# Expert outputs weighed on the way out of PSUM and added into one row per token by the scattering DMA

**Profiler page.** The page is one execution under the profiler, slowest core; times in us unless marked ns, Lnnn a source line. Parts: engine busy times, 40 slices in busy tenths (PEclk is TensorE's granted clock), DMA queues, the critical chain, the costliest instruction groups (busy, mean ns, idle before and its releaser), DMA issues.

```text
span 164.7 us, 3423 instructions
## 1 busy us (share of the span) xinstructions
PE 150.7 (91%) x1153; PEld 140.7 (85%) x1153; DVE 110.1 (67%) x288; ACT 90.0 (55%) x156; POOL 84.6 (51%) x107
## 2 busy tenths in 40 slices
PE   7888999898599999999999999999999999999650
PEld 6876888897499999999999999999999999988440
DVE  5658789867947666776667575757577663226873
ACT  7386222025365575666766676557666654324770
POOL 7900000057710577777777777777777774630000
PEclk9999999879999999999999999999999999999995
DMA  4899999301110011211112211111212211108952
GB/s 106 293 389 321 409 343 340 135 16 48 48 32 0 24 50 57 55 52 48 52 48 55 53 56 48 50 52 48 47 51 52 48 48 36 48 32 231 301 174 64
DMA packets 14337, 17.93 MB, mean 109 GB/s; under 512 B 1712, under 2 KB 10032, under 8 KB 14320
## 3 DMA queue, kind: packets, MB, share of 16 engines
q1 hardware_dynamic: 11888, 12.72, 23.9%
q0 software_dynamic: 2432, 4.99, 11.3%
HBM read 13.11 MB, written 4.59 MB: 107 GB/s over the span
## 4 chain that ended last, share of the span: by engine, by line
PE 60%; DMA 5%; DVE 3%; issue 2%; POOL 1%; SPq 1%; ACT 0%; DVEq 0%; POOLq 0%
PE p_y L623 17%; PE p_gate L517 6%; PE p_up L519 5%; PE p_up L518 5%; PE p_up L517 5%; PE p_gate L518 5%; PE p_gate L519 5%; DMA pair_in<-pair_rows 3%; PE p_y L633 3%; PE p_x L574 2%; DVE acc L1060 1%; DMA pair_rows<-y_row,dst_row 1%; PE p_h L586 1%; PE p_s L606 1%; POOL pair_rows L440 1%
## 5 line engine op out<-in xcount | busy, mean ns | idle before, releaser
L433 POOL DMA_INDIRECT slot_in<-mod_rows,src_row x38 | 38.9, 1023 | 37.2 <-DVE dst_row L1014 25.9
L736 ACT ACTIVATE silu<-p_gate 128x512 f32<-128x512 f32 x54 | 32.1, 596 | 42.2 <-PE p_gate L519 39.7
L1022 DVE TENSOR_TENSOR hidden<-silu,p_up 128x512 f32<-128x512 f32 x54 | 37.1, 686 | 25.7 <-PE p_up L519 15.1
L440 POOL DMA_INDIRECT pair_rows<-y_row,dst_row x38 | 38.3, 1009 | 23.0 <-ACT y_row L749 12.5
L1036 DVE TENSOR_TENSOR staged<-raw,staged 128x256 fp32r<-128x256 f32 x88 | 31.6, 421 | 15.8 <-ACT staged L729 15.0
L623 PE MATMUL p_y<-wt_down,hidden 128*128 x256 | 31.2, 275 | 0.0
L623 PEld LDWEIGHTS p_y<-wt_down,hidden 128*128 128x128 f32 x256 | 29.9, 192 | 0.1
L729 ACT ACTIVATE staged<-raw 128x1024 fp32r x22 | 23.3, 1057 | 1.8 <-issue 0.6
L517 PE MATMUL p_gate<-xt_hi,staged 128*128 128x256 f32 x64 | 19.3, 302 | 0.6
L519 PE MATMUL p_up<-xt_lo,staged 128*128 128x256 f32 x64 | 18.1, 283 | 0.0
L517 PE MATMUL p_up<-xt_hi,staged 128*128 128x256 f32 x64 | 18.1, 283 | 0.0
(11 more groups left out here) (194 smaller groups left out, 245.2 us busy)
## 6 DMA issues: line engine op xcount, KB each, us to landing
raw<-weights SPq DMA_DIRECT2D x8, 512.0 KB, 7.7
pair_in<-pair_rows SPq DMA_DIRECT2D x8, 256.0 KB, 5.5
wt_down<-weights SPq DMA_DIRECT2D x1, 1792.0 KB, 15.3
x_sb<-x_t SPq DMA_DIRECT2D x4, 256.0 KB, 5.4
mod_rows<-rows SPq DMA_DIRECT2D x2, 512.0 KB, 10.3
out<-acc SPq DMA_DIRECT2D x3, 256.0 KB, 3.4
slot_in<-mod_rows,src_row POOLq DMA_INDIRECT x38, 2.7
pair_rows<-y_row,dst_row POOLq DMA_INDIRECT x38, 2.3
```

Source lines behind the costliest of these rows:

```text
L433: nc.gpsimd.indirect_dma_start(slot_in[:, j % SLOT_RING, :], None, mod_rows[:, :], bass.IndirectOffsetOnAxis(src_row[:, m:m + 1], 0)).then ...
L440: nc.gpsimd.indirect_dma_start(pair_rows[:, :], bass.IndirectOffsetOnAxis(dst_row[:, m:m + 1], 0), y_row[:, r % Y_RING * 2 + n, :], None). ...
L736: nc.scalar.activation(silu[:, h % 2, :], p_gate[h % 2][:, :], ACT.Silu).then_inc(silu_ready, 1)
L1022: nc.vector.tensor_tensor(hidden[:, h % HIDDEN_RING, :], silu[:, h % 2, :], p_up[h % 2][:, :], ALU.mult)\
```

**Timings so far.**

| what | value |
|---|---|
| time, median of 3 runs | 167.09 us (166.82 to 167.19) |
| the profiled execution's own time | 166.48 us |
| its span | 164.7 us |
| TensorE (PE) busy | 150.7 us, 91% |
| VectorE (DVE) busy | 110.1 us, 67% |
| ScalarE (ACT) busy | 90.0 us, 55% |
| GpSimd (POOL) busy | 84.6 us, 51%, of it 77.2 us in 76 indirect DMAs |
| granted TensorE clock, mean | 0.979 |

**Task.**

```python
x1 = conditioned(x)                      # 2048 tokens of 128; a 128x128 linear layer per batch row of 256 tokens
out = swiglu(x1, shared)                 # 128 -> 512 -> 128 for every token
probs = softmax(x1 @ router_w.T)         # 7 experts
top_vals, top_idx = top_k(probs, 2)
top_vals = top_vals / (top_vals.sum(-1) + 1e-09)
for e in range(7):
    routed += combine[:, e:e + 1] * swiglu(x1, routed[e])   # combine holds the two weights of a token
return x + out + routed
```

**Change tried.** Each token's two routing weights are stored in two more columns of the row in DRAM that the gather reads, and arrive with it. VectorE picks the one that belongs to the slot (a slot of a second choice takes the second weight, one of a first choice the first; an empty slot any of them). The copy out of PSUM multiplies by it. The scatter adds into a table with one row for each token, filled with x beforehand by a DMA within DRAM; empty slots go to 256 spare rows. GpSimd starts a round's scatter only once that of the round before has landed. Four transfers read the table back and one add for each block follows. Eleven shared units instead of ten stand ahead of the routed rounds, the weights are computed after the second shared unit, and the rows for the gathers are stored after that.

```diff
@@
-GATHER_LEAD = 8
+GATHER_LEAD = 4
...
-    FRONT = 10
+    FRONT = 11
...
-        mod_rows = nc.dram_tensor("mod_rows", (TOKENS, H), F32, kind="Internal").ap()
-        pair_rows = nc.dram_tensor("pair_rows", (PAIRS + SLOTS, H), F32, kind="Internal").ap()
+        mod_rows = nc.dram_tensor("mod_rows", (TOKENS, H + TOP_K), F32, kind="Internal").ap()
+        routed_rows = nc.dram_tensor("routed_rows", (TOKENS + 2 * P, H), F32, kind="Internal").ap()
...
+        weight = rows[:, :, H:H + TOP_K].rearrange("p t k -> p k t")
...
-        COUNT_AFTER, CODES_AFTER, STAGE_AFTER, SLOTS_AFTER = 2, 6, 7, 8
+        COUNT_AFTER, CODES_AFTER, STAGE_AFTER, SLOTS_AFTER = 2, 6, 7, 9
...
-        COMBINE_AFTER = {LAST_UNIT - 3: 0, LAST_UNIT - 2: 1, LAST_UNIT - 1: 2}
+        COMBINE_AFTER = {LAST_UNIT - 1: [0, 1], LAST_UNIT: [2]}
...
@@ sync
-                if e == 1:
-                    sp.dma_start(acc[:, :, :], x.rearrange("(t p) h -> p t h", p=P)).then_inc(residual_in, 16)
             row_view = mod_rows.rearrange("(t p) h -> p t h", p=P)
+            rows_taken(sp, TILES - 1)
+            sp.wait_ge(weights_ready, 1)
             for first in range(0, TILES, TILES // 2):
-                rows_taken(sp, first + TILES // 2 - 1)
                 tiles = slice(first, first + TILES // 2)
-                sp.dma_start(row_view[:, tiles, :], rows[:, tiles, 0:H]).then_inc(rows_stored, 16)
+                sp.dma_start(row_view[:, tiles, :], rows[:, tiles, 0:H + TOP_K]).then_inc(rows_stored, 16)
+            sp.dma_start(routed_rows[0:TOKENS, :].rearrange("(p t) h -> p (t h)", p=P),
+                         x.rearrange("(p t) h -> p (t h)", p=P)).then_inc(residual_in, 16)
+            sp.dma_start(routed_rows[TOKENS:TOKENS + 2 * P, :], x[0:2 * P, :]).then_inc(residual_in, 16)
...
             for b in range(BLOCKS):
-                for k in range(TOP_K):
-                    sp.dma_start(pair_in[k][:, block_tiles(b), :], pair_view[k, :, block_tiles(b), :])\
-                        .then_inc(pairs_in[b][k], 16)
+                sp.dma_start(routed_in[:, block_tiles(b), :], routed_view[:, block_tiles(b), :])\
+                    .then_inc(routed_loaded[b], 16)
...
@@ gpsimd
-            def scatter(j):
-                r, n, m = WORK[j]
+            def scatter(r):
                 pool.wait_ge(y_taken, r + 1)
-                nc.gpsimd.indirect_dma_start(
-                    pair_rows[:, :], bass.IndirectOffsetOnAxis(dst_row[:, m:m + 1], 0),
-                    y_row[:, r % Y_RING * 2 + n, :], None).then_inc(y_scattered[r % Y_RING][n], 16)
+                if r >= 1:
+                    for n in range(len(TILES_OF[r - 1])):
+                        pool.wait_ge(y_scattered[(r - 1) % Y_RING][n], 16 * (uses(r - 1, n) + 1))
+                for n, m in enumerate(TILES_OF[r]):
+                    nc.gpsimd.indirect_dma_start(
+                        routed_rows[:, :], bass.IndirectOffsetOnAxis(dst_row[:, m:m + 1], 0),
+                        y_row[:, r % Y_RING * 2 + n, :], None, compute_op=ALU.add)\
+                        .then_inc(y_scattered[r % Y_RING][n], 16)
...
-            for j in range(SLOT_TILES):
-                gather(j)
-                if j >= GATHER_LEAD:
-                    scatter(j - GATHER_LEAD)
-            for j in range(SLOT_TILES - GATHER_LEAD, SLOT_TILES):
-                scatter(j)
+            for r in range(ROUTED + GATHER_LEAD):
+                if r == GATHER_LEAD:
+                    pool.wait_ge(dst_ready, 1)
+                    pool.wait_ge(residual_in, 16 * 2)
+                if r < ROUTED:
+                    for n in range(len(TILES_OF[r])):
+                        gather(FIRST_WORK[r] + n)
+                if r >= GATHER_LEAD:
+                    scatter(r - GATHER_LEAD)
...
@@ scalar
-                nc.scalar.activation(y_row[:, at:at + 2, :], p_y[:, 0:2 * H].rearrange("p (n h) -> p n h", h=H),
-                                     ACT.Copy).then_inc(y_taken, 1)
-
-            def weigh(b, k):
-                if b == 0:
-                    act.wait_ge(weights_ready, 1)
-                act.wait_ge(pairs_in[b][k], 16)
-                for t in range(b * BLOCK_TILES, (b + 1) * BLOCK_TILES):
-                    nc.scalar.activation(pair_in[k][:, t, :], pair_in[k][:, t, :], ACT.Copy,
-                                         scale=weight[:, k, t:t + 1]).then_inc(weighed, 1)
+                act.wait_ge(slot_weight_ready, FIRST_WORK[r] + 2)
+                for n, m in enumerate(TILES_OF[r]):
+                    taken = nc.scalar.activation(y_row[:, r % Y_RING * 2 + n, :], p_y[:, n * H:(n + 1) * H], ACT.Copy,
+                                                 scale=slot_weight[:, m:m + 1])
+                taken.then_inc(y_taken, 1)
...
@@ vector
+            def weigh_slots(r):
+                if r == 0:
+                    dve.wait_ge(cap_ready, 1)
+                for n, m in enumerate(TILES_OF[r]):
+                    j = FIRST_WORK[r] + n
+                    dve.wait_ge(slot_loaded[j % SLOT_RING], 16 * (j // SLOT_RING + 1))
+                    nc.vector.scalar_tensor_tensor(
+                        slot_weight[:, m:m + 1], slot_in[:, j % SLOT_RING, H:H + 1], first_cap[:, m:m + 1],
+                        slot_in[:, j % SLOT_RING, H + 1:H + 2], ALU.min, ALU.max).then_inc(slot_weight_ready, 1)
...
-            def shared_add(b):
+            def take_shared(b):
                 dve.wait_ge(s_y_summed, b + 1)
-                if b == 0:
-                    dve.wait_ge(residual_in, 16)
-                nc.vector.tensor_tensor(acc[:, block_tiles(b), :], acc[:, block_tiles(b), :],
-                                        p_s[:, :].rearrange("p (t h) -> p t h", h=H), ALU.add).then_inc(s_added, 1)
+                nc.vector.tensor_copy(acc[:, block_tiles(b), :], p_s[:, :].rearrange("p (t h) -> p t h", h=H))\
+                    .then_inc(s_taken, 1)
...
             def combine(b):
-                added = add_seconds(b)
-                after(marked(added[-1]))
-                add_firsts(b).then_inc(combined, 1)
+                dve.wait_ge(s_taken, b + 1)
+                dve.wait_ge(routed_loaded[b], 16)
+                nc.vector.tensor_tensor(acc[:, block_tiles(b), :], acc[:, block_tiles(b), :],
+                                        routed_in[:, block_tiles(b), :], ALU.add).then_inc(combined, 1)
...
+                if (kind, n) == ("S", 1):
+                    weigh_choices()
                 if (kind, n) == ("S", STAGE_AFTER):
-                    weigh_choices()
```

More of the change, by code:

```diff
@@ L149, in adaln_moe @@
         scale = sb("scale", [P, TILES])
-        weight = sb("weight", [P, TOP_K, TILES])
         picked = sb("picked", [P, TILES + 1, E], F16)
@@ L169, in adaln_moe @@
         second = sb("second", [P, SLOT_TILES])
-        pair_row = sb("pair_row", [P, SLOT_TILES])
+        first_cap = sb("first_cap", [P, SLOT_TILES])
+        token_row = sb("token_row", [P, SLOT_TILES])
         pair_int = sb("pair_int", [P, SLOT_TILES], I32)
@@ L184, in adaln_moe @@
         wt_down = sb("wt_down", [P, E + 1, CHUNKS * H])
-        slot_in = sb("slot_in", [P, SLOT_RING, H])
+        slot_in = sb("slot_in", [P, SLOT_RING, H + TOP_K])
+        slot_weight = sb("slot_weight", [P, SLOT_TILES])
         xt_hi = sb("xt_hi", [P, 2, 2 * P], F32R)
@@ L194, in adaln_moe @@
         acc = sb("acc", [P, TILES, H])
-        pair_in = [sb(f"pair_in{k}", [P, TILES, H]) for k in range(TOP_K)]
+        routed_in = sb("routed_in", [P, TILES, H])
         p_gate = [psum(f"p_gate{k}", [P, N]) for k in range(2)]
@@ L223, in adaln_moe @@
         y_scattered = [[sem(f"y_scattered{q}_{n}") for n in range(2)] for q in range(Y_RING)]
-        pairs_in = [[sem(f"pairs_in{b}_{k}") for k in range(TOP_K)] for b in range(BLOCKS)]
+        routed_loaded = [sem(f"routed_loaded{b}") for b in range(BLOCKS)]
         out_stored = sem("out_stored")
@@ L255, in adaln_moe @@
         codes_summed = sem("codes_summed")
-        routing_ready = sem("routing_ready")
+        src_ready = sem("src_ready")
+        dst_ready = sem("dst_ready")
+        cap_ready = sem("cap_ready")
+        slot_weight_ready = sem("slot_weight_ready")
         weights_ready = sem("weights_ready")
@@ L276, in adaln_moe @@
         s_y_summed = sem("s_y_summed")
-        s_added = sem("s_added")
-        weighed = sem("weighed")
+        s_taken = sem("s_taken")
         combined = sem("combined")
         block = ctx.enter_context(nc.Block())
-        COUNT_AFTER, CODES_AFTER, STAGE_AFTER, SLOTS_AFTER = 2, 6, 7, 8
+        COUNT_AFTER, CODES_AFTER, STAGE_AFTER, SLOTS_AFTER = 2, 6, 7, 9
         TURN_AFTER = {("S", 1): 1, ("S", 7): 2, ("P", MIDDLE): 3}
-        COMBINE_AFTER = {LAST_UNIT - 3: 0, LAST_UNIT - 2: 1, LAST_UNIT - 1: 2}
+        COMBINE_AFTER = {LAST_UNIT - 1: [0, 1], LAST_UNIT: [2]}
         BY_VECTOR = [3, 5]
@@ L353, in _ @@
                     sp.wait_ge(y_scattered[r % Y_RING][n], 16 * uses(r, n))
```

(80 more changed lines are left out.)

**Forecast.** TensorE was taken to bound the routed rounds, with GpSimd nearly as full, then a closing chain. Front zero in sum, loop waits mostly hidden, tail 1.2 us shorter: 165.9 us, range 163.0 to 171.5.

**After the run.** New time over old: 1.178, so slower.

The changed kernel takes 196.37 us (median; 194.72 to 196.92 over ten executions), the kernel before, on the same chips, 166.95 us. The ratio is 1.178 with a 95% interval of 1.173 to 1.184: 29 us slower. The profiled execution has a span of 196.2 us, against 164.7 before; it took 197.97 us, 1.6 above the median, so about 2 of the 31.5 us between the two spans are its own. Executions of one kernel fall into a faster and a slower state, a per cent or two apart, so where a comparison of medians is close the lowest time of a kernel's runs is given beside it.

The account below looks back on a forecast made before the run.

Parts of the forecast that it names:

- GpSimd is nearly as full as TensorE: Routed rounds: gathers and scatters, 1.26 us each, cost GpSimd 4.4 us a round; TensorE needs about 4.5.
- A scatter keeps its 0.96 us and 0.30 of issue when it adds: Each scatter: GpSimd cost stays 0.96 us plus 0.30 of issue; an adding scatter lands after 3.5 us instead of 2.3.
- The wait is hidden behind two gathers and costs 1 us behind one: Routed rounds: waiting for the previous round's scatter to land costs GpSimd about 5 us, mostly hidden by four rounds of lead.
- One more shared unit ahead: Front: one more shared unit before the experts costs 2.27 us, one fewer behind them; zero in sum.
- The end is shorter: Tail: last scatter lands about 153 instead of 147, four reloads not eight; last add 160.3 instead of 161.52, 1.2 us saved.
- The way to the other side: Routed loop: adding scatters landing after 4.5 us cost GpSimd over 1 us every round, TensorE stalls; about 175 us.

**Why the prediction was wrong.**

**The main cause.** A scatter that adds holds GpSimd 1.60 us where one that writes holds it 1.01, and GpSimd had no time to spare. 38 scatters of 0.6 us more are 23 us. With writing instead of adding, which leaves the sums out, the changed kernel fell from 196.4 to 171.6 us. With even and odd rounds sent to two tables, so that a scatter waits only for the round before the last, adding took 181.6 us and writing 160.6. And plain writes to the two tables, with useless GpSimd work as long as the difference ahead of each, took 182.7 (lowest run 179.6, adding 181.0). The second cause is the wait for the round before: the two tables alone brought the adding kernel from 196.4 to 181.6. By the distance between the first and the last scatter, which grew by 35.2 us (90.3 to 125.5): 19.1 are the adding, 15.5 the waits behind adding scatters, 0.6 the rest. Taken in the other order, 7.8 are the waits behind writing scatters and 26.8 the adding on top of them.

How full GpSimd was before the change is read from its trace. First the windows view of the routed rounds (stretch, length, busy time and instructions of TensorE, its weight loads, VectorE, ScalarE and GpSimd, granted clock, DMA share, GB/s), then GpSimd's timeline, with the first wait after the first scatter:

```profile
54.70:135.00 80.30, 79.77 (x653) 77.44 (x652) 53.74 (x127) 52.81 (x87) 62.02 (x61) 1.00 0.19 51
```

```profile
134.24 1.16 POOL L440 DMA_INDIRECT pair_rows<-y_row,dst_row  x1 [0.30 <-issue]
136.05 0.96 POOL L440 DMA_INDIRECT pair_rows<-y_row,dst_row  x1 [0.65 <-DVE y_row L1050]
```

61 indirect DMAs of 62.02 us in all and 61 issue gaps of 0.30 are 80.3 us, the whole stretch. TensorE was busy 79.77 us of it. Both engines were full, and the page's 51% for GpSimd did not show it.

Point by point:

- *GpSimd is nearly as full as TensorE, 4.4 us a round against 4.5.* Near, but the wrong way around. The 0.96 us of a DMA was read from the last rounds; over all 76 the profile's page of the kernel before has 1.02 for a gather and 1.01 for a scatter, which with the issue gap makes 4.5 to 4.6 us a round. TensorE needed 4.35: the last matmuls of its first routed round start at 52.05 us and those of its last at 143.33, 21 rounds later. GpSimd kept up since gathers for the first rounds were done ahead. So there was no room, and whatever lengthens GpSimd's own instruction goes nearly whole into the time: useless work that put 0.20 us on each writing scatter gave 5.9 us, 0.47 gave 14.6.
- *A scatter keeps its 0.96 us and 0.30 of issue when it adds; only its landing gets later.* This is the step that failed: the growth of the instruction stood in the sum at nothing, without a reason. The landing was forecast well (3.5 us, measured 3.3), but the instruction grew by 0.6 us. With 1.90 us for a scatter and 1.3 for a gather, GpSimd needs 38 x 3.2 = 122 us over 22 rounds, 5.5 a round, and TensorE starves: 12.6 us of waiting for gathered rows ahead of one group of its matmuls.
- *The wait is hidden behind two gathers and costs 1 us behind one, six times, 5 us in all, most of it covered by the lead.* About right for rounds with gathers between: behind two gathers the usual 0.30 us of idle but for once, behind one 0.99 to 1.94, 5.8 us beyond the usual gap in six waits. As a whole it was too small: the trace has nine such waits of 16.2 us. The term left out the last rounds, when no gathers are left to cover anything: there adding scatters waited 3.58, 2.41 and 2.57 us, writing ones 2.0 each time. It also took the wait to end with the landing; the next scatter began 0.7 to 0.8 us behind it. And a lead covers nothing once GpSimd is the limit, since it is used up and never won back.
- *One more shared unit ahead, 2.3 us, given back at the end.* Nothing speaks against it, and it was not measured by itself: the first scatter came 2.6 us later, but over the kernels with the same eleven units ahead it stood anywhere from 55.4 to 59.7 us.
- *The end is shorter: half the reload, no weighing.* Held: 7.3 us were forecast from the landing of the last scatter to the last add (153 to 160.3), 7.5 measured (186.03 to 193.57). The 153 itself was added up too low: 144.99 and 2.3 and 3 and a landing of 3.5 are 153.8, which leaves 0.4 us of the 1.2 saved. From the last scatter to the end it is 13.4 us, before 19.7. With neither adding nor waits the kernel took 160.6 us, 6.3 below the kernel before. The gain is real, in kernels that leave the additions out; the two costs together are nearly six times as large (196.4 less 160.6).
- *The way to the other side: adding scatters that land after 4.5 us, 175 us.* It named the right instruction and the wrong resource: they landed after 3.3 us, and it was GpSimd's own time that ran out.

The Trainium skill, "DMA: Bandwidth & Descriptors", section "SWDGE vs HWDGE vs iDMA", has the descriptors of an indirect DMA computed by a program on GpSimd's cores; by that rule what a DMA does to its rows can cost GpSimd time, and the traces agree (1.01 against 1.60 us for the same 128 rows). The same page, "Anatomy of one DMA — SWDGE (gpsimd) path", calls descriptor generation a small, variable part of a fixed 2 us that is mostly the receipt of the write. For the size of the landing the traces agree (2.3 us, writing). As to how small the part is, the measurement decides otherwise: the instruction alone holds GpSimd 1.0 us writing and 1.6 adding, which bound this kernel.

Not tried: a scatter that adds in the kernel before, which would read rows that nothing had filled.

**What to carry to other kernels.**

Price a DMA on the engine that issues it, by its duration as an instruction and the issue gap ahead of it, and compare one round of that engine with one round of the bounding one: an engine that the profile's page shows at 51% busy over the span was full in all but the last routed rounds. The check takes one window of the trace: busy time plus issue gaps against its length. An option of a DMA, such as adding, is measured as an instruction before work is moved into it. A wait for the DMA just issued is free only while other work stands between, so it is counted apart for the rounds in which that work has run out, with the time from landing to restart in it.

**What the hardware showed that was not expected.**

The adding scatter moves its rows in many more packets. The software queue of the page, first of the changed kernel, then of the same kernel with writing scatters:

```profile
q0 software_dynamic: 6688, 5.02, 20.6%
```

```profile
q0 software_dynamic: 2432, 5.02, 11.2%
```

For the same 5.02 MB, 4256 packets more, 112 for each of the 38 scatters: 32 become 144 for 128 rows. That these packets are what takes GpSimd longer was not tested; the two go together. The 8-byte longer rows of the gather left its packets and its time as they were.

TensorE waited 12.3 us at the end of the changed kernel. The windows view of the last 9 us (stretch, length, busy time and instructions of each engine, granted clock, DMA share, GB/s):

```profile
187.00:196.00 9.00, 2.08 (x8) 1.78 (x8) 3.43 (x6) 0.00 (x0) 0.00 (x0) 0.50 0.79 233
```

The granted clock is 0.50, 1.2 GHz, and a group of four of the last matmuls took 1.23 us, against 0.71 for the same group at the end of the kernel before. An add that waits ahead of the last hidden tile so costs a little more than its wait: 0.5 us here, a trifle beside the rest.

The clock also fell where gathers came late. From 140 to 151 us TensorE was busy 6.8 of 11 us, and from 151 to 155 its granted clock was 0.61; sixteen matmuls that elsewhere took 1.79 us took 3.40. From there until 170.4 us the chain that ended last runs through TensorE and no longer through GpSimd. What this added to the time was not measured by itself; it is part of the 35.2 us above.
